# Reads ahead of two stage joins, a finish in mid-unit, and new places for the steps of two attention stages

## The diff under test

- Stage b, last batch: tiles 3 to 5 of the turned rows get buffers of their own (over the probabilities), so they no longer wait until the stores of tiles 0 to 2 have left theirs.
- Stage b's block no longer waits for its last stores; the wait (`rows_stored`) stands in c, in front of the experts' weights. The first two chunks of `scratch_hdT` are read together with the dense weights, in the last batch of b.
- Stage c: a group's `moe_finish` is two units behind its `mix` start instead of one, between the gate and the low parts of that unit; each gather starts one unit later, but the first, which stays.
- Stage d: the first head group of queries and keys is read at the end of c's block instead of at the start of d's. For that the tiles of d lie elsewhere, and the query groups lie in reversed order.
- The places of steps in b and d are changed, and single steps can be moved in one batch alone (`moved`): in d five kinds of batch 1 are placed about 0.3 group earlier, and the value projections of batch 0 are placed 1.516 groups earlier, ahead of that batch's first scores.

```diff
-        placed = sorted(((at + length * b, b, args, name) for at, (name, args) in steps for b in range(B)),
+        placed = sorted(((at + length * b + moved.get((name, b), 0.0), b, args, name)
+                         for at, (name, args) in steps for b in range(B)),
...
-    "b": dict(ahead=0.219, firsts=0.557, turn=0.839, max_in=0.964, front=0.931, keep=1.600, rows_out=0.992,
-              normed=1.337, uT0=0.140, uT1=0.187, qk=0.314, qk_each=0.349, qk_by=0.164, cut=0.330, router=1.064,
-              place=1.419, later_pe={}, later_act={"rms": -0.008},
+    "b": dict(ahead=0.219, firsts=0.557, turn=0.839, max_in=0.964, front=0.944, keep=1.600, rows_out=0.992,
+              normed=1.347, uT0=0.113, uT1=0.187, qk=0.314, qk_each=0.349, qk_by=0.164, cut=0.336, router=1.064,
+              place=1.521, moved={}, later_pe={}, later_act={"rms": -0.008},
...
-    "d": dict(ahead=0.383, firsts=0.673, turn=1.0, max_in=1.148, front=0.0, keep=-0.051, rows_out=1.42, normed=0.026,
-              uT0=0.14, uT1=0.30, qk=0.36, qk_each=0.35, qk_by=0.30, cut=0.33,
-              trim=0.04, later_pe={}, later_act={}, later_dve={}, later_pool={}),
+    "d": dict(ahead=0.383, firsts=0.673, turn=1.000, max_in=1.148, front=0.000, keep=-0.051, rows_out=1.420,
+              normed=0.038, uT0=0.140, uT1=0.188, qk=0.360, qk_each=0.363, qk_by=0.167, cut=0.330, trim=0.080,
+              moved={("norm", 1): -0.308, ("uT", 1): -0.259, ("qk", 1): -0.344, ("cut", 1): -0.289, ("trim", 1): -0.308, ("trim", 0): -0.070, ("v", 0): -1.516},
+              later_pe={}, later_act={}, later_dve={}, later_pool={}),
...
+        over_probs = Zone(nc, low.stack, keep, probs_place, probs_place + 2 * HG * pw * 4)
+        hdT_end = [over_probs.sb(f"b_hdT_end{k}", [P, NT - 3, KC, TT], F32R) for k in range(2)]
...
+    def turned(b, i):
+
+        if b == B - 1 and i >= 3:
+            return hdT_end[0][:, i - 3], hdT_end[1][:, i - 3]
+        return hdT_hi[:, i % 3], hdT_lo[:, i % 3]
...
+                for k in range(3):
+                    sp.wait_ge(c[f"hdT_out{k}"].sem, at("hdT_out0", 1))
                 prefetch(sp)
...
-                act.wait_ge(c[f"hdT_out{i % 3}"].sem, at("hdT_out0", b, 32 * (i // 3)))
-                act.activation(hdT_hi[:, i % 3].rearrange("p k q -> p (k q)"), ps[:, bank, 0:KC * TT],
+                if b == B - 1 and i >= 3:
+                    act.wait_ge(c["pv_mm"].sem, at("pv_mm", b))
+                else:
+                    act.wait_ge(c[f"hdT_out{i % 3}"].sem, at("hdT_out0", b, 32 * (i // 3)))
+                act.activation(turned(b, i)[0].rearrange("p k q -> p (k q)"), ps[:, bank, 0:KC * TT],
...
+    def rows_stored(sp):
+
+        for k in range(3):
+            sp.wait_ge(c[f"hdT_out{k}"].sem, rows_done[k])
...
+    def first_stack(sp):
+
+        sp.wait_ge(c["parts_out"].sem, at("parts_out", 0))
+        begun["sp"].load_group(0, 0)
...
                 for g in range(GROUPS):
-                    step.load_group(0, g)
+                    if g or not local:
+                        step.load_group(0, g)
...
-                if not local:
-                    for k in range(3):
-                        sp.wait_ge(c[f"hdT_out{k}"].sem, c[f"hdT_out{k}"].at(B - 1))
-
...
-GATHER_AT = {8: range(0, 2), **{n: range(n - 7, n - 6) for n in range(9, 19)}}
+GATHER_AT = {n: range(n - 8, n - 7) for n in range(8, 20)}
...
+def load_chunk(sp, scratch, hd, hd_in, c):
+
+    for k in range(2):
+        sp.dma_start(hd[c % 2][:, k].bitcast(F32), scratch["hdT"][k, :, :, c * CN:(c + 1) * CN]).then_inc(hd_in[c % 2], 16)
...
+def load_dense(sp, io, dw_raw, dw_in, scratch, hd, hd_in):
+    for c in range(2):
+        load_chunk(sp, scratch, hd, hd_in, c)
     for e in range(SL):
...
-            hd_rows(0)
...
-            hd_rows(1)
+            rows_stored(sp)
             for e in range(SL, SL + E_N):
                 weights(e)
...
             ahead("sp", sp, "t", UNITS - 2)
+            sp.wait_ge(s["up_mm"], 2 * SL * (NCH - 1))
+            sp.wait_ge(s["h_upd"], group_added[GATHERS - 1])
+            early.first_stack(sp)
...
                 gate(n)
                 if ends:
                     variance(n // SL - 1)
+                if n - 2 in MOE_AT:
+                    moe_finish(MOE_AT[n - 2])
                 ahead("dve", dve, "h", n)
                 lows(n)
...
                     mix(MOE_AT[n])
-                if n - 1 in MOE_AT:
-                    moe_finish(MOE_AT[n - 1])
```

More of the change, by code:

```diff
@@ L111, with __init__ @@
 class Order:
-    def __init__(self, steps, length, units):
-        placed = sorted(((at + length * b, b, args, name) for at, (name, args) in steps for b in range(B)),
+    def __init__(self, steps, length, units, moved={}):
+        placed = sorted(((at + length * b + moved.get((name, b), 0.0), b, args, name)
+                         for at, (name, args) in steps for b in range(B)),
                         key=lambda x: x[0])
@@ L609, with __init__ @@
 PLACES = {
[L610 to L612 removed]
+    "b": dict(ahead=0.219, firsts=0.557, turn=0.839, max_in=0.964, front=0.944, keep=1.600, rows_out=0.992,
+              normed=1.347, uT0=0.113, uT1=0.187, qk=0.314, qk_each=0.349, qk_by=0.164, cut=0.336, router=1.064,
+              place=1.521, moved={}, later_pe={}, later_act={"rms": -0.008},
               later_dve={"norm": -0.045, "turn": 0.065, "route": 0.021}, later_pool={}),
[L614 to L616 removed]
+    "d": dict(ahead=0.383, firsts=0.673, turn=1.000, max_in=1.148, front=0.000, keep=-0.051, rows_out=1.420,
+              normed=0.038, uT0=0.140, uT1=0.188, qk=0.360, qk_each=0.363, qk_by=0.167, cut=0.330, trim=0.080,
+              moved={("norm", 1): -0.308, ("uT", 1): -0.259, ("qk", 1): -0.344, ("cut", 1): -0.289, ("trim", 1): -0.308, ("trim", 0): -0.070, ("v", 0): -1.516},
+              later_pe={}, later_act={}, later_dve={}, later_pool={}),
 }
 class Early:
[L623 to L624 removed]
+    def __init__(self, prepare, step, wait_free, rows_stored, first_stack):
+        self.rows_stored = rows_stored
+        self.prepare, self.step, self.wait_free, self.first_stack = prepare, step, wait_free, first_stack
 def stage_heads(nc, keep, m, low, front, io, h, ident, identb, local, routing, scratch, used, q=None, staging=None,
[L628 removed]
+                prefetch=None, k_home=None):
     L = "d" if local else "b"
@@ L652, in stage_heads, with query_stack @@
     rest = front.sb(f"{L}_rest", [P, KC, T], F32)
-    q_st = low.sb(f"{L}_q_st", [ROWS, H, T], BF16)
+    pw = 2 * TT + 2 if local else T
+    def query_stack():
+        return low.sb(f"{L}_q_st", [ROWS, H, T], BF16)
+    if local:
+        probs = low.sb("d_probs", [TT, 2, HG, pw], F32)
+        neg_rest = low.sb("d_neg_rest", [TT, NT, HG], F32)
+        assert low.place <= k_home
+        low.place = k_home
+    else:
+        q_st = query_stack()
     k_st = low.sb(f"{L}_k_st", [ROWS, H, T], BF16)
@@ L658, in stage_heads @@
     neg_part = low.sb(f"{L}_neg_part", [TT, NT, 3, HG], BF16)
-    neg_rest = low.sb(f"{L}_neg_rest", [TT, NT, HG], F32)
+    if not local:
+        neg_rest = low.sb("b_neg_rest", [TT, NT, HG], F32)
     negT = low.sb(f"{L}_negT", [3 * HG, T], BF16)
-    pw = 2 * TT + 2 if local else T
-    probs = low.sb(f"{L}_probs", [TT, 2, HG, pw], F32)
+    if not local:
+        probs_place = low.place
+        probs = low.sb("b_probs", [TT, 2, HG, pw], F32)
     pv_sb = low.sb(f"{L}_pv_sb", [P, GROUPS, T], F32)
@@ L667, in stage_heads, with q_heads, k_heads @@
     oT = low.sb(f"{L}_oT", [P, 2, KC, TT], F32)
+    if local:
+        q_st = query_stack()
+    def q_heads(g):
+        at = (GROUPS - 1 - g if local else g) * HG
+        return slice(at, at + HG)
+    def k_heads(g):
+        return slice(g * HG, (g + 1) * HG)
     with ExitStack() as banks:
@@ L828, in stage_heads @@
     order = Order(steps_of_batch, GROUPS,
-                  {"uT", "qk", "router", "place", "v", "first", "turn", "back", "oT", "wo", "hdT"})
+                  {"uT", "qk", "router", "place", "v", "first", "turn", "back", "oT", "wo", "hdT"}, at_["moved"])
     SPLITS = 1 if local else KC * 2
@@ L974, in load_group @@
                 sp.wait_ge(c["sec_mm"].sem, at("sec_mm", b - 1, (g + 1) * N_SEC))
-            for n, dst in enumerate((q_st, k_st)):
-                sp.dma_start(dst[0:STACK, g * HG:(g + 1) * HG], scratch["stacks"][n, :, g * HG:(g + 1) * HG])\
+            for n, dst in enumerate((q_st[0:STACK, q_heads(g)], k_st[0:STACK, k_heads(g)])):
+                sp.dma_start(dst, scratch["stacks"][n, :, g * HG:(g + 1) * HG])\
                   .then_inc(c[f"stacked{g}"].sem, 16)
@@ L1008, in step @@
                 sp.wait_ge(c["hdT_lo"].sem, at("hdT_lo", b, i + 1))
-                for k, x in enumerate((hdT_hi, hdT_lo)):
+                for k, x in enumerate(turned(b, i)):
                     sp.dma_start(scratch["hdT"][k, :, :, b * T + i * TT:b * T + (i + 1) * TT],
-                                 x[:, i % 3].bitcast(F32)).then_inc(c[f"hdT_out{i % 3}"].sem, 16)
```

(58 more changed lines are left out.)

2 lines of the change are left out of this document (removed).

## What the kernel has to compute

```python
h = _L0_tok_ref(x, L0_tok_W, L0_tok_b)                  # moving averages over the batch, a projection
h = h + _L0_attn_ref(_layernorm(h), Wq, Wk, Wv)         # one causal head with rotary tables
h = h + _L0_ffn_ref(_layernorm(h), ...)                 # 16 causal heads; dense FFN; 8 experts, the best 2
h = h + _L1_attn_ref(_layernorm(h), Wqkv, Wout)         # 16 heads, window of 128, rotary
h = h + _L1_ffn_ref(_layernorm(h), w1, b1, w2, b2)      # quantised linear, gelu, quantised linear
```

```python
h = x + rmsnorm(o @ wo, attn_norm_w)                                       # o: 16 causal heads
dense_out = h + rmsnorm((silu(h @ w1) * (h @ w3)) @ w2, ff_norm_w)
topw, topi = top_k(softmax(x @ router_w), 2)
sparse_out = rmsnorm(sum_k topw[k] * expert(topi[k], x), moe_norm_w)
```

## Baseline

| | us |
|---|---|
| time, median of 3 runs | 1709.37 (1703.15 to 1717.59) |
| the profiled execution: its time | 1704.7 |
| the profiled execution: its span | 1702.9 |
| TensorE matmuls busy | 1415.5 (83%) |
| VectorE busy | 1097.5 (64%) |
| ScalarE busy | 705.8 (41%) |
| GpSimd busy | 317.9 (19%) |
| 927 to 1090 us (units of c with experts behind them): TensorE busy | 157.58 of 163 |
| 1320 to 1395 us (within d): TensorE busy | 68.06 of 75 |

### One profiled run, no edit

The page is one execution under the profiler, slowest core; times in us unless marked ns, Lnnn a source line. Parts: engine busy times, 40 slices in busy tenths (PEclk is TensorE's granted clock), DMA queues, the critical chain, the costliest instruction groups (busy, mean ns, idle before and its releaser), DMA issues. The chain is left out here.

```text
span 1702.9 us, 27954 instructions
## 1 busy us (share of the span) xinstructions
PE 1415.5 (83%) x10126; PEld 1080.7 (63%) x10126; DVE 1097.5 (64%) x2433; ACT 705.8 (41%) x1437; POOL 317.9 (19%) x243
## 2 busy tenths in 40 slices
PE   4578777899889899796889999979588979989676
PEld 3467676566566566553777888768564656657436
DVE  5576655767767767763554443677486777858596
ACT  1222231355455445453444553435233434334385
POOL 1111112133033033201000003743112220300000
PEclk8689887899999999898899999988798999999888
DMA  4000016044054054031702333323256252330002
GB/s 138 1 1 1 1 56 176 25 141 116 5 170 119 7 178 109 26 112 32 247 28 79 103 103 101 89 81 105 52 128 181 79 164 56 130 91 2 4 1 73
DMA packets 102584, 141.04 MB, mean 83 GB/s; under 512 B 30467, under 2 KB 91372, under 8 KB 102444
## 3 DMA queue, kind: packets, MB, share of 16 engines
q1 hardware_dynamic: 85644, 120.67, 24.0%
q0 software_dynamic: 12672, 13.45, 3.0%
q10 hardware_dynamic: 4134, 5.13, 1.0%
HBM read 77.27 MB, written 61.27 MB: 81 GB/s over the span
## 5 line engine op out<-in xcount | busy, mean ns | idle before, releaser
L1261 ACT ACTIVATE b_probs<-b_ps 125x500 f32<-125x500 f32 (+1 forms) x352 | 189.1, 568 | 134.0 <-PE b_ps L1122 122.3
L1522 DVE TENSOR_REDUCE b_neg<-b_ps 125x1 f32<-125x500 f32 (+3 forms) x304 | 181.3, 642 | 46.7 <-PE b_ps L1087 43.1
L1261 ACT ACTIVATE d_probs<-d_ps 125x504 f32<-125x504 f32 (+1 forms) x176 | 100.3, 589 | 152.1 <-PE d_ps L1122 134.4
L1082 PE MATMUL b_ps<-b_k_st,b_q_st 96*125 96x500 bf16 (+3 forms) x512 | 143.6, 344 | 12.1 <-DVE b_neg L1522 11.9
L1118 PE MATMUL b_ps<-b_q_st,b_k_st 99*125 99x500 bf16 (+3 forms) x512 | 141.5, 333 | 7.5 <-ACT b_probs L1261 7.1
L1522 DVE TENSOR_REDUCE d_neg<-d_ps 125x2 f32<-125x504 f32 (+2 forms) x176 | 115.4, 675 | 48.2 <-PE d_ps L1087 47.5
L1082 PEld LDWEIGHTS b_ps<-b_k_st,b_q_st 96*125 96x125 bf16 x512 | 65.3, 148 | 53.6 <-DVE b_neg L1522 29.8
L1118 PEld LDWEIGHTS b_ps<-b_q_st,b_k_st 99*125 99x125 bf16 x512 | 63.6, 142 | 52.6 <-ACT b_probs L1261 32.9
L140 PE MATMUL c_ps<-c_hd,c_dw_hi 128*128 128x500 f32 x192 | 79.1, 412 | 21.2 <-DMA c_hd<-scratch_hdT 12.7
L2152 POOL DMA_INDIRECT c_rows<-scratch_slot_out,slot x48 | 62.3, 1299 | 169.8 <-DMA scratch_slot_out<-c_obufs 149.6
L1141 PE MATMUL b_ps<-b_probs,b_v_ext 125*32 125x238 f32 (+6 forms) x1408 | 93.3, 377 | 0.2
(11 more groups left out here) (381 smaller groups left out, 3843.7 us busy)
## 6 DMA issues: line engine op xcount, KB each, us to landing
scratch_stacks<-b_part SPq DMA_DIRECT2D x48, 375.0 KB, 4.0
scratch_stacks<-d_part SPq DMA_DIRECT2D x48, 375.0 KB, 3.9
b_q_st<-scratch_stacks SPq DMA_DIRECT2D x16, 562.5 KB, 5.2
b_k_st<-scratch_stacks SPq DMA_DIRECT2D x16, 562.5 KB, 7.1
d_q_st<-scratch_stacks SPq DMA_DIRECT2D x16, 562.5 KB, 5.1
d_k_st<-scratch_stacks SPq DMA_DIRECT2D x16, 562.5 KB, 6.5
c_xrows<-scratch_slots SPq DMA_DIRECT2D x54, 128.0 KB, 2.0
c_ew_raw<-in_L_ffn_ew_dram SPq DMA_DIRECT2D x24, 256.0 KB, 5.7
```

Source lines behind the costliest of these rows:

```text
L1082: mm = pe.matmul(out[:, k], q_st[0:STACK, hh, i * TT:(i + 1) * TT], k_st[0:STACK, hh, k0:k0 + n], start=k == 0, stop=True, skip_group_chec ...
L1261: act.activation(dst, second_out(x, unit), ACT.Exp).then_inc(c["exp"].sem, 1)
L1522: dve.tensor_reduce(dst, ps[:TT, bank, 0:per * n].rearrange("p (m n) -> p m n", n=n), AX_X, ALU.max, negate=True).then_inc(c["maxed"].sem, 1)
```

## Expected

The prediction took TensorE to set the pace except at the two stage joins, where it stands still. Its terms, 4 + 8 + 2 + 2 = 16 us, took 1709.4 to 1693 us, range 1680 to 1707.

## Timing with the edit

Run time went down by 2.5%.

The kernel takes 1664.36 us after the change (median of 4 runs, 1660.92 to 1670.53) against 1707.3 us before (4 runs): a ratio of 0.9754, 95% interval 0.972 to 0.9787, so 42 us less by the ratio (42.9 by the medians). The forecast was 1693 us, with a range from 1680 to 1707. The differences of the medians themselves are up to 2.6 us off.

What follows compares the result with a forecast made beforehand.

Steps and rivals of the forecast that it cites:

- Expert groups: Feed-forward stage: taking the finish out from behind GpSimd's power frees at most TensorE's 8.6 us gate-product wait; credited 2 us.
- The last attention's steps: Last attention: waits for the negated maxima's rows total 12.5 us; moving batch 1's front earlier may save 2 us.
- First join: Join into the feed-forward stage: first chunk's 12.7 us wait goes, weight load still waits for the split; credited some 4 us.
- Second join: Join into the last attention: 15.9 us wait for the first head group; early reads and batch 0's value projections credited 8 us.
- The adverse case: Front steps pulled forward on VectorE delay the maxima releasing TensorE, about 1.5 us in twelve groups: 18 against 16, 1711 us.

## Looking back

### Why the prediction was wrong

The sign was right, the size was not: 16 us were forecast, 42 came. The main cause lies in the second half of the feed-forward stage: VectorE's finish of an expert group (its rows are scaled by their norm and added) waited for the norm's power on GpSimd, this power stood behind four gathers of expert rows in GpSimd's queue, and the gathers waited for VectorE's last finish. With the finish a unit later and in mid-unit (a unit is one chunk of 500 tokens with one slice of the dense weights), and each gather but the first a unit later, this loop is open. With that part alone the kernel took 1693.2 us (ratio 0.9905, 0.9875 to 0.9935), 16.3 us less, where 2 were forecast. With everything but that part the gain was 20.8 us, against 42 for the whole. The last attention's new places alone gave 10.6 us, where 2 were forecast, and the reads ahead of both joins alone 12.3, where 4 + 8 were. The three add up to 39.2 of the 42 us, within their intervals. The new places in the causal heads' stage, for which nothing was forecast, were not tried alone: that stage took 493.9 to 499.5 us in six traces with the old ones and 491.6 and 487.4 us in two with the new, so some us may be theirs.

- **Expert groups, forecast 2 us, at most 8.6; measured 16.3.** This is the step that failed. It took one wait of TensorE, 8.6 us for the gate product, as the bound of the gain, and called TensorE nearly full there. The fullness (157.58 us busy of 163) was read from 927 to 1090 us, where mostly the experts' tiles run and only the first two of twelve groups are finished (from 1078.95 us on). In the units that finish the groups, 1043 to 1206.4 us, TensorE was busy 143.20 of 163.40 us, at a granted clock of 0.93, and VectorE stood 16.8 us for the power. One closed turn of the loop, from power to power, took 8.7 us. After the change the same units took 145.60 us, 17.8 less. Of these, 10.1 us are TensorE's idle time (20.2 to 10.1): 6.3 at the wait that the forecast knew (8.6 to 2.3) and 3.9 at the normed rows of the last attention's early front, which a stopped VectorE had also made late (4.5 to 0.6), less 0.1 elsewhere. The other 7.7 us are busy time of the same 758 matmuls, at a granted clock of 0.98. So the loop's cost stood in a second wait and in the clock as well. With the finish a unit later but still at the unit's end, these units took 150.4 us: the lag with the later gathers is worth 13.0 us, the place in mid-unit 4.8.
- The Trainium skill, "GPSIMD Engine Reference", section "When to use GPSIMD", says that a DMA issued through GpSimd has its descriptors generated by GpSimd's own cores. The trace agrees in that the 48 gathers hold that engine for 62.3 us, 1299 ns each, and the power behind four of them has to wait.
- **The last attention's steps, forecast 2 us; measured 10.6.** This term was mis-sized too, and for another reason than was given. The forecast named TensorE's waits for the rows of negated score maxima (12.5 us), which did not shrink with the places alone (18.2) and little in the whole change (11.3), and the earlier front of batch 1, which gave nothing: without the shifts of single batches the gain was 11.6 us. What counted were the places that all batches share. In each of the two later batches they cut one wait of 1.6 us to 0.5 and remove one of 1.8. Of the 5.0 us by which the second batch shrank, 3.25 are idle time of TensorE and 1.75 busy time. The granted clock fell to its lower level behind three waits of that batch before, and behind two after, and one such fall costs about 1.7 us (an estimate from the granted clock of 0.86 over 12 us). "The work stays the same" was true and missed that the same matmuls ran faster. In the traces the places alone give 8.1 of the 16.5 us by which the whole change shortens the way from this stage's first scores to its last weighted values; what gives the rest is open.
- The Trainium skill, "TensorE: Matmul & The Clock Gate", section "HAM oscillation — how this bites in real kernels", tells of waits between blocks of matmuls that bring the clock down again and again. The trace agrees in kind, but its waits are shorter than those of the page's example, and the measurement decides: behind waits of 1.6 and 1.8 us the granted clock was 0.50 (1370 to 1372 and 1384 to 1386 us of the kernel before).
- **First join, forecast 4 us; measured 6.5.** The mechanism was right: with the chunk read ahead, the split of the first weights is what ends the wait. The credit was for the stage's earlier end alone, and that was worth 3.2 us (from the last weighted values to the next stage's first weight copy, 30.8 to 27.6 us). The other 3.3 us is what the chunk had cost beyond the split: the first matmul came 5.6 us behind that first copy, and now 2.3.
- **Second join, forecast 8 us; 5.8 with the reads alone, nothing in the whole change.** That the masks would be waited for in place of the head group was right: 15.9 us became 10.0, and with the reads alone the first scores came 5.8 us sooner behind the last up-projection (26.2 to 20.4). In the whole change they do not (26.3), since the first batch's value projections now stand in front of them; with those in front, leaving the early read out costs nothing that shows (27.5 without it, 27.3 with it). The forecast credited both parts; they cover the same wait. That the reads' 12.3 us agree with the 4 + 8 forecast for the two joins is luck: the parts were 6.5 and 5.8.
- **The adverse case**, front steps in the way of the maxima at 1.5 us in each of twelve groups, did not come; no row had been named for the 1.5 us. A trace of it may be in batch 0: with the shifts of single batches it takes 136.8 us, without them 134.0, and only with them does TensorE wait there 3.3 us for the normed rows and 5.1 us for the maxima's rows.

### What to carry to other kernels

Where two engines wait for each other once per iteration, time one turn of the loop in the timeline and compare it with the iteration. One wait of the engine that you believe to be the bottleneck is no bound for what such a loop costs: look at all its waits in that stretch, and at its clock. Here most of the gain (13.0 of 17.8 us) came with asking for a result one iteration ahead of its use. Read the fullness of an engine from the iterations that the change touches. Where two parts of a change close the same hole, count the hole once.

### What the runs showed that was not expected

- The granted clock carries part of the gain. In the feed-forward units 7.7 of 17.8 us are the same matmuls at 0.98 and not 0.93. In the last attention waits of only 1.6 and 1.8 us were each followed by a stretch at the lower level.
- In the later batches of the last attention TensorE waits once for the rows of negated maxima, 3.3 to 5.5 us, while the DMA engines are at some 0.8 of their time (1390 to 1402 us of the kernel before: 0.79). In the profiled run of the whole change the wait is missing in one of the two such batches, which takes 85.8 us where the other takes 91.4. With all but the finish both were there. The queues show what differed. ScalarE's queue issues the maxima's rows, and SyncE's the next head group's large reads (562.5 KB each). In the fifteen such batches with the wait, over the eight traces, the first of these reads follows the first of these rows by 0.8 us; in the one without it, by 1.6 us. There first with the wait (all but the finish), then without it (the whole change):

```profile
1378.84 1.80 ACTq L1284 DMA_DIRECT2D d_q_st<-d_negT  x3
1379.66 0.30 SPq L1010 DMA_DIRECT2D d_q_st<-scratch_stacks  x1
```

```profile
1360.71 1.90 ACTq L1284 DMA_DIRECT2D d_q_st<-d_negT  x3
1362.32 0.30 SPq L1010 DMA_DIRECT2D d_q_st<-scratch_stacks  x1
```

- TensorE was at its lower clock just then (the first score matmul behind the maxima took 0.63 us there and 0.43 us in the other trace). The reads are for the next batch and wait for score matmuls of this one, so they may have come too late to stand in the rows' way. That the large reads hold up the small rows was not tested by a run. If they do, issuing them behind the rows would be worth some 5 us in each later batch (an estimate from 85.8 us without the wait and 90.9 us for the same batch in all but the finish).
